# Guarded attention: the masked queries made by ScalarE in four scaled copies, not by one Pool operation

### Which function is being tuned?

```python
def _L1_xattn_ref(encoded, decoded, Wq, bq, Wk, bk, Wv, bv, gamma, beta):
    q = decoded @ Wq.T + bq
    k = encoded @ Wk.T + bk
    v = encoded @ Wv.T + bv
    ...                                   # split into 16 heads of 8
    qk = jnp.einsum('bhqd,bhkd->bhqk', q, k)
    qk = jnp.where(jnp.isnan(qk), -jnp.inf, qk)
    attn = jax.nn.softmax(qk, axis=-1)
    attn = jnp.where(jnp.isnan(attn), 0.0, attn)
    v = jnp.where(jnp.isnan(v), 0.0, v)
    z = jnp.einsum('bhqk,bhkd->bhqd', attn, v)
    z = z.reshape(B, Sq, D)
    x = z + decoded
    mu = jnp.mean(x, axis=-1, keepdims=True)
    var = jnp.var(x, axis=-1, keepdims=True)
    return (x - mu) * jax.lax.rsqrt(var + LN_EPS) * gamma + beta
x = x + _L1_xattn_ref(ctx_1024, _layernorm(x, axis=-1), ...)
```

### What was edited?

In `L1_xattn` alone, Pool's product of qT with the mask is left out, and ScalarE makes the same block in four operations, one per head of a group, each a copy of qT scaled by one column of the mask. They stand in ScalarE's step behind qT and kT, with a wait for them to be written. The other eight attentions are unchanged.

```diff
--- before.py
+++ after.py
@@ attention_pool @@
             nc.gpsimd.tensor_tensor(k.kblock[:, b2, :, :], kT, masks, ALU.mult).then_inc(keys.did["kblock_done"], 1)
             qT = k.qT[:, b2, :].rearrange("p (o n) -> p o n", o=1).broadcast_to([P, GH, P])
-            nc.gpsimd.tensor_tensor(k.qblock[:, b2, :, :], qT, masks, ALU.mult).then_inc(keys.did["qblock_done"], 1)
+            if keys.name != "L1_xattn":
+                nc.gpsimd.tensor_tensor(k.qblock[:, b2, :, :], qT, masks, ALU.mult).then_inc(keys.did["qblock_done"], 1)
@@ attention_act @@
             else:
                 nc.scalar.activation(k.kT[:, b2, :], k.ps_k, ACT.Copy).then_inc(project.did["kT_done"], 1)
+            if project.name == "L1_xattn":
+                after(act, c, "kT_done", it, 2)
+                for h in range(GH):
+                    mm = nc.scalar.activation(k.qblock[:, b2, h, :], k.qT[:, b2, :], ACT.Identity,
+                                              scale=k.key_scale[:, project.a, h:h + 1], bias=k.zeros[:, 0:1])
+                mm.then_inc(project.did["qblock_done"], 1)
```

### What did one profiled run look like?

The page is one execution under the profiler, slowest core; times in us unless marked ns, Lnnn a source line. Parts: engine busy times, 40 slices in busy tenths (PEclk is TensorE's granted clock), DMA queues, the critical chain, the costliest instruction groups (busy, mean ns, idle before and its releaser), DMA issues. The chain is left out here.

```text
span 4790.9 us, 214418 instructions
## 1 busy us (share of the span) xinstructions
PE 3961.2 (83%) x84180; PEld 2710.9 (57%) x84180; DVE 3071.2 (64%) x11232; ACT 2120.0 (44%) x5929; POOL 2991.4 (62%) x4949
## 2 busy tenths in 40 slices
PE   8999977255899988656999997658888998889988
PEld 5766644133466666423666774435555766667766
DVE  4666668422455699787555664753335768888866
ACT  5755555011344455365566664112224543336632
POOL 6776632276555799688556762038887777777810
PEclk9999988555899988756999997879998999999999
DMA  3000012433100122200000002114431000000000
GB/s 96 5 13 20 20 28 58 80 63 57 38 0 0 18 40 39 36 1 1 2 0 14 23 19 53 45 42 78 78 62 40 0 13 17 16 11 1 0 13 24
DMA packets 380508, 139.56 MB, mean 29 GB/s; under 512 B 216486, under 2 KB 373238, under 8 KB 380054
## 3 DMA queue, kind: packets, MB, share of 16 engines
q1 hardware_dynamic: 345430, 107.60, 9.5%
q0 software_dynamic: 34816, 28.34, 4.2%
HBM read 91.46 MB, written 43.85 MB: 28 GB/s over the span
## 5 line engine op out<-in xcount | busy, mean ns | idle before, releaser
L1083 DVE TENSOR_REDUCE rowmax<-ps 128x16 f32<-128x1024 f32 x512 | 626.7, 1224 | 526.9 <-PE ps L687 526.1
L907 ACT ACTIVATE probT<-ps 128x1024 f32<-128x1024 f32 x512 | 522.1, 1020 | 584.7 <-PE ps L705 584.4
L730 PE MATMUL ps<-v,probT 64*64 64x64 f32 x36864 | 769.7, 228 | 4.0 <-DVE o L1076 2.4
L705 PE MATMUL ps<-prob,kT 32*64 32x256 f32 x9216 | 750.0, 397 | 13.5 <-issue 7.9
L730 PEld LDWEIGHTS ps<-v,probT 64*64 64x64 f32 x36864 | 688.7, 141 | 77.9 <-issue 16.2
L687 PE MATMUL ps<-kblock,qT 32*64 32x256 f32 x8192 | 702.5, 411 | 3.4 <-issue 2.6
L585 POOL TENSOR_TENSOR kblock<-kT,key_scale 128x512 f32<-128x512 f32 x576 | 599.3, 1040 | 23.3 <-ACT kT L872 11.8
L587 POOL TENSOR_TENSOR prob<-qT,key_scale 128x512 f32<-128x512 f32 x576 | 601.5, 1044 | 0.0
L561 POOL TENSOR_TENSOR vareps<-moments,eps 128x1 f32<-128x1 f32 x522 | 99.6, 191 | 669.2 <-DVE negmean L1019 669.0
L687 PEld LDWEIGHTS ps<-kblock,qT 32*64 32x64 f32 x8192 | 218.8, 133 | 347.2 <-PE ps L687 210.8
L878 ACT ACTIVATE oT<-ps 128x128 f32<-128x128 f32 x512 | 142.3, 278 | 560.5 <-DVE v L1046 376.8
(11 more groups left out here) (376 smaller groups left out, 9293.7 us busy)
## 6 DMA issues: line engine op xcount, KB each, us to landing
ctxT<-in_ctxT SPq DMA_DIRECT2D x256, 64.0 KB, 1.9
held<-in_g_w SPq DMA_DIRECT2D x16, 836.0 KB
ctxT<-in_ctxT SPq DMA_DIRECT2D x256, 32.0 KB, 1.9
table<-prob SPq DMA_DIRECT2D x32, 256.0 KB, 2.3
x_dram<-x_res SPq DMA_DIRECT2D x32, 256.0 KB, 2.4
x_res<-x_dram SPq DMA_DIRECT2D x16, 512.0 KB, 7.3
x_res<-in_x SPq DMA_DIRECT2D x8, 512.0 KB, 7.5
x_res<-in_e_w SPq DMA_DIRECT2D x64, 64.0 KB, 1.8
```

The costliest lines, as they stand in the source:

```text
L705: mm = nc.tensor.matmul(out.rearrange("p (h s) -> p h s", h=GH), k.kT[rows, buf, S * b:S * b + S], k.qblock[rows, buf, :, S * b:S * b + S] ...
L730: mm = nc.tensor.matmul(k.ps_o[S * b:S * b + S, u, S * hh:S * hh + S], k.probT[rows, buf, at:at + S], k.v9[rows, buf, (HD + 1) * h:(HD + 1 ...
L907: nc.scalar.activation(k.probT[:, b5, :], k.s2.rearrange("p c n -> p (c n)"), ACT.Exp).then_inc(soft.did["guard_done" if soft.name == "L1_ ...
L1083: nc.vector.tensor_reduce(spread, heads, AX.X, ALU.max).then_inc(soft.did["max_raw"], 1)
```

### How fast was the old version?

| | |
|---|---|
| time, median of 3 | 4801.99 us (4789.66 to 4809.24) |
| profiled execution, its time / its span | 4792.67 / 4790.9 us |
| granted TensorE clock, mean | 0.885 |
| TensorE busy | 3961.2 us (83%) |
| VectorE busy | 3071.2 us (64%) |
| ScalarE busy | 2120.0 us (44%) |
| Pool busy | 2991.4 us (62%) |

### Faster or slower?

New time over old: 0.9886, so faster.

The changed kernel takes 4742.74 us, median of 4 (4739.33 to 4747.65), against 4796.57 us for the kernel before beside it (median of 4): ratio 0.9886, 95% interval 0.9861 to 0.9911. It is faster by 54 us, or 1.1%; measured once more beside another set of runs it was faster by 38 us, ratio 0.9924 (0.9908 to 0.9941).

The account below looks back on a forecast made before the run. Pool was taken to bound L1_xattn before, VectorE after: a step of about 5.5 us instead of 5.78, 0.28 us times 64 or 18 us. Allowing for a slower case at 4822 us, it predicted 4784 us, range 4764 to 4808.

Parts of the forecast that it names:

- Pool bounds the stage before: In L1_xattn's 64 tiles, step 5.78 us, Pool was taken as the fullest engine, 94.6% busy, with VectorE behind at 91.5%.
- the copies are free: On ScalarE, four added copies cost at most 1.95 us per tile and fall into its 2.3 us idle gap before L894.
- The slower case that the forecast allowed for: In L1_xattn, a two-step chain through Exp and copies taking 12.2 us: step 6.1 us, kernel 4822 us; chance of slower 0.18.
- VectorE sets the step after: In L1_xattn after the change, VectorE was to bound, with 5.3 us of work and a step of about 5.5 us.
- its work is 0.915 x 5.78 = 5.3 us: VectorE's work per L1_xattn tile, from its busy share times the step; with some idle left, a step of about 5.5 us.
- at the utmost 31 us: The gain over L1_xattn's 64 tiles if all of VectorE's idle time were to go; 18 us was expected.
- A second reading: Most of VectorE's 0.5 us idle per tile was taken as its wait for TensorE before the reduce (L1083), 0.52 us.

### Why was the prediction wrong?

**The cause.** The kernel got faster (54 us by the medians, 38 us when it was measured again) because Pool's line of operations, which had almost no idle time, set the step of this stage, and it lost an operation of 1.04 us: the step of the stage, one for each of 64 tiles, fell from 5.783 to 5.067 us, which is 45.1 us. With the product put back into the changed kernel, its output unread, the step was 5.786 us again and the kernel took 4789.6 us; with Pool's product and the copies on ScalarE both left out the step was 5.117 us, no better than with the copies.

**Right: Pool bounds the stage before.** The forecast said so from its 94.6% busy share. Cutting a Pool operation of 0.53 us (the min of the values' guard) from the old kernel took 0.37 us from the step, and one more VectorE operation of 0.28 us cost 0.007 us.

**Right: the copies are free.** They are four at 0.48 us, in ScalarE's idle time of 2.3 us. Added to the old kernel they cost 0.04 us a step in the profiled execution and nothing clear of noise in the kernel's time; in the changed kernel the step was 5.057 us with them behind xn and 5.067 with them ahead of it. The slower case that the forecast allowed for, a chain over two steps through the exponential and the copies, was not there.

**Right in kind: VectorE sets the step after.** One more VectorE operation of 0.28 us made the new step 0.27 us longer, with Pool's wait for VectorE up from 0.10 to 0.47 us a step; and with 0.53 us taken from Pool, Pool waited 1.0 us a step for VectorE and the step did not fall.

**The step that failed: "its work is 0.915 x 5.78 = 5.3 us".** This took VectorE's busy time for its work and made it the floor: step 5.5 us, gain 18 us, at the utmost 31 us. But 0.79 us of those 5.3 were stretch, time by which an operation gets longer because of one that runs on the other engine. Four operations on VectorE took longer beside Pool's in the old kernel than they do in the new one: post 0.58 against 0.28 us, x_res 0.47 against 0.29, two of the small ones on rowmax 0.65 against 0.34 together. The longest of them, post, ended 0.15 us after Pool's product in every step, wherever in the product it had started. After the change they shrank, VectorE's busy time per step was 4.62 us, and its busy share stayed at 91%. The sum that would have been right, as the new trace tells it, is the step less the stretch, with what one operation (negmean) gained: 5.78 - 0.79 + 0.12 = 5.11 us; measured 5.07. The trace of the kernel before had a sign of it that the prediction did not use: two VectorE operations of one shape and kind, 128x128 with two inputs from SBUF, differ there by 0.19 us (x_res 0.47, post times its gain 0.29).

A second reading was off, without much weight in the sum: most of VectorE's 0.5 us of idle time was put down to its wait for TensorE before the reduce, 0.52 us a step. That wait belongs to the start of the stage, which lies in the window from 1600 us; from 1700 to 1900 us it was 0.8 us in all, 0.02 us a step. The 0.48 us of idle time there stood almost wholly between VectorE's own operations, and 0.45 us of it was left after the change.

**Stretch is mutual.** The old step minus Pool's 1.04 us would be 4.74; the new one is 5.07. Pool's unchanged operations took a part back: kblock 1.04 to 1.37 us and nmr 0.19 to 0.32, one or the other of them now beside VectorE's 0.69 us guard of the exponentials, and a new wait of 0.10 us for negmean. The power, which had been beside the guard before, gave 0.22 back, and five small ones 0.13 together. Pool's operations also overlapped each other by 0.10 us a step less (their durations add up to 10.3 us more than Pool's busy time in 200 us before, and to 7.8 us more after). All of it is -1.04 + 0.33 + 0.13 + 0.10 - 0.22 - 0.13 + 0.10 = -0.73; measured -0.72. In the old kernel, with the guard cut to 16 columns, the power fell by 0.347 us and the step by 0.345.

The Trainium skill has this as a rule: its page "SBUF — State Buffer", section "Who interferes with whom", says that VectorE and GpSimd share one pair of ports as an exclusive lock, which a VectorE operation wants if it has two SBUF inputs, against a GpSimd operation that reads SBUF, or runs in a two-port mode (`tensor_scalar` can), and that the later one blocks for the whole of the other. The traces agree in part. The operations that were stretched on VectorE have two SBUF inputs (post, x_res, the first rest of rowmax) or are tensor_scalar (the clamp of rowmax, negmean, the guard), and the bn_stats, with one input, stayed at 0.28 to 0.29 us in every run. Behind Pool's products and sums they did block until the other's end. But beside two kinds of Pool operation they did not: in the changed kernel post started 0.2 to 0.4 us before the end of v_low, a tensor_scalar on Pool, and took 0.28 us in all 40 cases, and the two-input rests of rowmax, started inside the power, took 0.17 to 0.18 us. And the guard, started inside the power, kept its 0.68 us in the old kernel, while the power, which had started first, grew. There the measurement decides, and not the rule.

**Not the clock.** TensorE's granted clock in the stage went from 0.85 to 1.00, and one could take this for the cause. Two more matmuls per step in the old kernel raised it to 0.98, and the step became longer, 5.92 us, although TensorE waited longer for xn than before (38.3 us in 200, where it was 29.5). So a higher clock alone doesn't shorten the step. And with 0.53 us cut from Pool alone, with no copies in the kernel, the old step fell by 0.37 us.

### What carries over to other kernels?

Before an engine's busy time is taken as a floor, compare the durations of operations of one shape, and the shortest with the mean of one line: where VectorE and Pool both ran with little idle time here, what was measured included what each waited for the other, and a cut on the one shortened the other. The floor was then nearer to the time of the unstretched operations, and a cut on the engine that bounds was worth most of its length (0.72 of 1.04 us, 0.37 of 0.53). When two lines are both full, test which of them sets the step by adding a small operation to each, and look whether the other engine starts to wait; here 0.28 us on VectorE cost 0.27 us in one kernel and nothing in the other, at the same busy share.

### What was not expected of the hardware?

- A Pool power on 128x2 took from 0.70 to 1.10 us (means of a run), by what VectorE did at the time: 0.723 us in the old kernel with the guard cut, 1.070 with it.
- The end of a stretched operation is fixed by the other engine: post ended 0.14 to 0.17 us after Pool's product in all 35 steps of the old kernel from 1700 to 1900 us, at durations from 0.28 to 0.65 us.
- Less work made the stage slower: with 0.53 us cut from Pool in the changed kernel the step went from 5.067 to 5.297 us, with VectorE's guard at 0.89 us for 0.69. And more work on the engine that bounds did not make it slower: with the negated means moved from VectorE to Pool in the old kernel the step was 5.663 us in one profiled execution, for 5.783. Where operations of the two engines fall in each other's time was worth some 0.1 to 0.2 us of a 5 us step, in either direction.
- TensorE's granted clock went down to 0.85 with TensorE 89% busy (that same cut, 1700 to 1900 us) and was 1.00 at 86% (the changed kernel). In the first its longest wait for VectorE's o was 1.4 us, in the second its longest waits were 0.8. What decides was not looked into.
